# A decoder layer on eight cores: quantised codes in quarters, a last layer norm that only centres, fewer idle products, and a new order of the vector work ahead of the FFN

## The diff under test

- The codes are made, transposed and copied in four quarters of 256 columns where there were two halves of 512. ScalarE copies all four quarters of the transposed codes (before, each of ScalarE and VectorE copied a half). The first product of the codes is spread between the transposes.
- The last layer norm takes off the mean alone, while ScalarE takes the square root; the factor 1/deviation is put into the silu (`scale=`) and into the silu-up product.
- The products of ones behind the code products are 38 and no longer 65.
- The table load of the silu stands behind the two copies of `x3T_hi` and no longer ahead of them.
- VectorE: `x3T_lo` stands ahead of the row constant, of `a_lo` and of the third quarter of a weight split; `a_lo` (the low half of the low rank input's weights) moved to there from its place ahead of the residual; the low half of the low rank input (`t_st`) stands ahead of the two additions of the constant to the residual; the silu-up product of block 0 stands between the two low halves of up's next chunks, one split earlier than before.

```diff
@@ -125,7 +125,7 @@
 COLUMN_SLOT = 42
 KEY_SLOTS = QUARTERS * NG
 NSLOT = 44
-WARM = (140, 20, 65)
+WARM = (140, 20, 38)
 def at_slot(i, lag):
@@ -363,8 +363,9 @@
     a_turned, a_hi_made, a_lo_made = sem("a_turned"), sem("a_hi_made"), sem("a_lo_made")
     col_done, col_made = sem("col_done"), sem("col_made")
     code_affine, code_scaled, coded = sem("code_affine"), sem("code_scaled"), sem("coded")
-    code_turned, q1_out = sem("code_turned"), [sem("q1_out0"), sem("q1_out1")]
+    code_turned, q1_out = sem("code_turned"), sem("q1_out")
     row_done, prod_done = sem("row_done"), sem("prod_done")
+    x3_scaled = sem("x3_scaled")
     x3_turned, x3_hi_made, x3_lo_made = sem("x3_turned"), sem("x3_hi_made"), sem("x3_lo_made")
     ga_hi, ga_lo, t_done, t_hi, t_lo = (sem(n) for n in ("ga_hi", "ga_lo", "t_done", "t_hi", "t_lo"))
     gb_hi, gb_lo, db_hi, db_lo = sem("gb_hi"), sem("gb_lo"), sem("db_hi"), sem("db_lo")
@@ -727,24 +728,38 @@
             keep_warm(WARM[1], 2)
-            for h in range(2):
-                pe.wait_ge(coded, h + 1)
-                for k in range(KCH):
-                    last = pe.transpose(bank[6 + h][:, :].bitcast(BF16)[:, k * P:(k + 1) * P],
-                                        code[:, (KCH * h + k) * P:(KCH * h + k + 1) * P], ident_b[:, :])
+            def turn_codes(i):
+
+                pe.wait_ge(coded, i + 1)
+                wait(pe, q1_out, i - 1)
+                for k in range(2 * i, 2 * i + 2):
+                    last = pe.transpose(bank[6 + i % 2][:, :].bitcast(BF16)[:, k % 2 * P:(k % 2 + 1) * P],
+                                        code[:, k * P:(k + 1) * P], ident_b[:, :])
                 last.then_inc(code_turned, 1)
-            for h in range(2):
-                for half in range(2):
-                    if h == 0:
-                        pe.wait_ge(q1_out[half], 1)
-                    if (h, half) == (0, 1):
-                        for k in range(NK):
-                            last = pe.matmul(bank[6][:, 0:2], q1T[:, k, :], ones[:, 0:2], start=(k == 0), stop=(k == NK - 1))
-                        last.then_inc(row_done, 1)
-                    for k in range(KCH * half, KCH * (half + 1)):
-                        last = pe.matmul(bank[C_BANK[h]][:, :], q1T[:, k, :], q2[:, k, h * HALF:(h + 1) * HALF],
-                                         start=(k == 0), stop=(k == NK - 1))
-                last.then_inc(prod_done, 1)
+
+            def code_product(i, h):
+
+                pe.wait_ge(q1_out, i + 1)
+                for k in range(2 * i, 2 * i + 2):
+                    last = pe.matmul(bank[C_BANK[h]][:, :], q1T[:, k, :], q2[:, k, h * HALF:(h + 1) * HALF],
+                                     start=(k == 0), stop=(k == NK - 1))
+                if i == 3:
+                    last.then_inc(prod_done, 1)
+
+            turn_codes(0)
+            turn_codes(1)
+            code_product(0, 0)
+            turn_codes(2)
+            code_product(0, 1)
+            turn_codes(3)
+            code_product(1, 0)
+            code_product(2, 0)
+            code_product(3, 0)
+            for k in range(NK):
+                last = pe.matmul(bank[6][:, 0:2], q1T[:, k, :], ones[:, 0:2], start=(k == 0), stop=(k == NK - 1))
+            last.then_inc(row_done, 1)
+            for i in range(1, 4):
+                code_product(i, 1)
             keep_warm(WARM[2], 7)
@@ -1033,15 +1048,21 @@
             root(3, KC)
-            for h in range(2):
+            def column_copy(h):
                 act.wait_ge(col_done, h + 1)
                 nc.scalar.activation(colsum[:, h * HALF:(h + 1) * HALF], bank[SUM_BANK[h]][:, :], ACT.Copy).then_inc(col_made, 1)
+
+            column_copy(0)
             act.wait_ge(code_affine, 1)
             cols = slice(HALF, D)
             nc.scalar.activation(xn[:, cols], bank[Y_BANK[1]][:, :], ACT.Identity, scale=CSC, bias=CBI).then_inc(code_scaled, 1)
-            act.wait_ge(code_turned, 1)
-            nc.scalar.activation(q1T[:, 0:KCH, :], bank[6][:, :].bitcast(BF16)[:, 0:HALF].rearrange("p (k t) -> p k t", k=KCH),
-                                 ACT.Copy).then_inc(q1_out[0], 1)
+            for i in range(4):
+                act.wait_ge(code_turned, i + 1)
+                nc.scalar.activation(q1T[:, 2 * i:2 * i + 2, :],
+                                     bank[6 + i % 2][:, :].bitcast(BF16)[:, 0:2 * P].rearrange("p (k t) -> p k t", k=2),
+                                     ACT.Copy).then_inc(q1_out, 1)
+                if i == 0:
+                    column_copy(1)
             act.wait_ge(a_loaded, 16)
             nc.scalar.activation(a_hi[:, :, :], a_raw[:, :, :], ACT.Copy).then_inc(ga_hi, 1)
             split_high(NATT + 3)
@@ -1057,11 +1078,11 @@
             root(4, KC + 1)
-            nc.scalar.activation(warm[:, 0:1], warm[:, 1:2], ACT.Silu)
             for h in range(2):
                 act.wait_ge(x3_turned, h + 1)
                 nc.scalar.activation(x3T_hi[:, KCH * h:KCH * (h + 1), :],
                                      bank[4 + h][:, :].rearrange("p (k t) -> p k t", k=KCH), ACT.Copy).then_inc(x3_hi_made, 1)
+            nc.scalar.activation(warm[:, 0:1], warm[:, 1:2], ACT.Silu)
             lora_high(0)
             split_high(NATT + 4)
             act.wait_ge(t_done, 1)
@@ -1072,7 +1093,10 @@
                 act.wait_ge(used, used_count(GATE[b] + 1))
                 wait(act, hid_made, b)
                 n = block_width(b)
-                nc.scalar.activation(sil[:, 0:n], bank[gate_bank(b)][:, 0:n], ACT.Silu).then_inc(sil_made, 1)
+                if b == 0:
+                    act.wait_ge(x3_scaled, 1)
+                nc.scalar.activation(sil[:, 0:n], bank[gate_bank(b)][:, 0:n], ACT.Silu,
+                                     scale=rstd[:, KC + 1:KC + 2]).then_inc(sil_made, 1)
             def hidden_high(b):
                 act.wait_ge(h_turned, b + 1)
@@ -1180,7 +1204,7 @@
             def norm_stats(n, src, h):
                 return nc.vector.bn_stats(stats[:, n, h, :], src[:, h * HALF:(h + 1) * HALF])
-            def norm_root(k, n, m=1, factor=1.0):
+            def norm_root(k, n, m=1, factor=1.0, meanwhile=None):
                 at = slice(n, n + m)
@@ -1188,6 +1212,8 @@
                     last = nc.vector.bn_aggr(mv[:, i, :], stats[:, i, :, :].rearrange("p h c -> p (h c)"))
                 last.then_inc(ln_var, 1)
                 dve.wait_ge(ln_var, k)
+                if meanwhile:
+                    meanwhile()
                 nc.vector.tensor_scalar(shift[:, at], mv[:, at, 0], -1.0, None, ALU.mult)
                 link(nc.vector.tensor_scalar(var[:, at], mv[:, at, 1], EPS, None, ALU.add))
                 dve.wait_ge(ln_dev, k)
@@ -1214,6 +1240,12 @@
                     cols = slice(h * HALF, (h + 1) * HALF)
                     nc.vector.tensor_scalar(dst[:, cols], src[:, cols], mv[:, n, 0:1], rstd[:, n:n + 1],
                                             ALU.subtract, ALU.mult).then_inc(ln_x[0], 1)
+
+            def centre(n, dst, src):
+                for h in range(2):
+                    cols = slice(h * HALF, (h + 1) * HALF)
+                    nc.vector.tensor_scalar(dst[:, cols], src[:, cols], mv[:, n, 0:1], None,
+                                            ALU.subtract).then_inc(ln_x[0], 1)
             def x_low(t):
                 for h in range(2):
@@ -1421,11 +1453,11 @@
             link(norm_step(n2, CSC))
             nc.vector.scalar_tensor_tensor(out=CBI, in0=shift[:, n2:n2 + 1], scalar=CSC, in1=Z1,
                                            op0=ALU.mult, op1=ALU.add).then_inc(code_affine, 1)
-            for h in range(2):
-                cols = slice(h * HALF, (h + 1) * HALF)
-                if h == 0:
-                    dve.wait_ge(code_affine, 1)
-                    link(nc.vector.tensor_scalar(xn[:, cols], bank[Y_BANK[0]][:, :], CSC, CBI, ALU.mult, ALU.add))
+            dve.wait_ge(code_affine, 1)
+            for i in range(4):
+                cols = slice(i * HALF // 2, (i + 1) * HALF // 2)
+                if i < 2:
+                    link(nc.vector.tensor_scalar(xn[:, cols], bank[Y_BANK[0]][:, cols], CSC, CBI, ALU.mult, ALU.add))
                 else:
                     dve.wait_ge(code_scaled, 1)
                 link(nc.vector.tensor_scalar(xn[:, cols], xn[:, cols], 0.0, QMAX, ALU.max, ALU.min))
@@ -1436,17 +1468,9 @@
             for h in range(2):
                 cols = slice(h * HALF, (h + 1) * HALF)
                 dve.wait_ge(col_made, h + 1)
-                if h == 1:
-                    dve.wait_ge(code_turned, 2)
-                    nc.vector.tensor_copy(q1T[:, KCH:NK, :],
-                                          bank[7][:, :].bitcast(BF16)[:, 0:HALF].rearrange("p (k t) -> p k t", k=KCH)
-                                          ).then_inc(q1_out[1], 1)
                 ins = nc.vector.scalar_tensor_tensor(out=xres[:, cols], in0=colsum[:, cols], scalar=S12D1, in1=bank[Y_BANK[h]][:, :],
```

(30 more changed lines are left out.)

## What the kernel has to compute

```python
x = x + attn(layernorm(x), Wq, Wk, Wv, Wo)              # 32 heads of 32, rotary, softmax over 512 keys
x = x + xattn(layernorm(x), ctx, s1, z1, s2, z2)
x = x + ffn(layernorm(x), gate_w, up_w, down_w, gate_a, gate_b, up_a, up_b, down_a, down_b)

def xattn(x1, x2, ...):                                 # fake_quant(x, s, z) = (clip(round(x/s + z), 0, 255) - z) * s
    return fake_quant(x1, s1, z1) @ fake_quant(x2, s2, z2)

def ffn(x, ...):                                        # D = 1024, hidden 2752, rank 16
    gate = x @ gate_w.T + (x @ gate_a.T) @ gate_b.T
    up   = x @ up_w.T   + (x @ up_a.T)   @ up_b.T
    h = silu(gate) * up
    return h @ down_w.T + (h @ down_a.T) @ down_b.T
```

## Where the time went without the edit

| | us |
|---|---|
| median of 3 runs | 302.55 (301.84 to 315.32) |
| the profiled execution's own time | 302.31 |
| its span on the slowest core (0) | 300.5 (all cores 298.6 to 300.5) |
| TensorE busy in the span | 280.6 (93%) |
| VectorE busy | 244.5 (81%) |
| ScalarE busy | 192.9 (64%) |
| stretch 180.00 to 188.00: TensorE busy | 6.83 of 8.00 |
| stretch 188.00 to 195.50 | 7.12 of 7.50 |
| stretch 195.50 to 205.00 | 9.49 of 9.50 |
| stretch 205.00 to 216.00 | 10.47 of 11.00 |
| stretches 216 to 230, 230 to 245, 245 to 260, 260 to 275, 275 to 290 | all of each |

### Its profile

The page is one execution under the profiler, slowest core; times in us unless marked ns, Lnnn a source line. Parts: engine busy times, 40 slices in busy tenths (PEclk is TensorE's granted clock), DMA queues, the critical chain, the costliest instruction groups (busy, mean ns, idle before and its releaser), DMA issues.

```text
span 300.5 us, 4754 instructions; the slowest of 8 cores (298.6 to 300.5 us)
## 1 busy us (share of the span) xinstructions
PE 280.6 (93%) x1823; PEld 232.3 (77%) x1825; DVE 244.5 (81%) x351; ACT 192.9 (64%) x270; POOL 54.4 (18%) x38
## 2 busy tenths in 40 slices
PE   8798999999988999898888998999999999999994
PEld 8786888888857877776765664788788898988993
DVE  2696898764678999988989868899989998987922
ACT  1424956768847747856867765477677887866510
POOL 0092082033101110844852000000000000000000
PEclk9999999999999999999997999999999999999999
DMA  6989359583964031049059999946999999990002
GB/s 161 304 289 355 113 160 301 183 261 111 224 232 140 2 85 57 1 130 254 3 149 294 333 296 316 343 148 209 309 336 311 366 341 299 355 308 7 0 2 70
DMA packets 16662, 61.29 MB, mean 204 GB/s; under 512 B 1440, under 2 KB 6240, under 8 KB 12544
## 3 DMA queue, kind: packets, MB, share of 16 engines
q1 hardware_dynamic: 16640, 60.99, 64.0%
HBM read 60.46 MB, written 0.52 MB: 203 GB/s over the span
## 4 chain that ended last, share of the span: by engine, by line
PE 63%; DVE 24%; DMA 4%; issue 3%; POOL 3%; ACT 1%; SPq 1%; ACTq 0%; DVEq 0%
PE bank L508 31%; PE bank L822 11%; PE bank L547 8%; DMA base_raw<-watt 4%; PE bank L578 3%; POOL k_rot L1136 3%; DVE pT_lo L1290 2%; DVE ext_lo L1168 2%; PE bank L627 2%; PE bank L588 2%; DVE base_lo L1176 2%; DVE k_rot L1252 1%; DVE bank L1259 1%; DVE base_lo L1168 1%; DVE neg_max L1285 1%
## 5 line engine op out<-in xcount | busy, mean ns | idle before, releaser
L1168 DVE TENSOR_TENSOR ext_lo<-ext_raw,w_hi 128x2048 fp32r<-128x2048 f32 (+2 forms) x19 | 42.5, 2242 | 5.4 <-ACT w_hi L894 5.2
L894 ACT ACTIVATE w_hi<-base_raw 128x2048 fp32r<-128x2048 f32 (+1 forms) x20 | 38.3, 1922 | 12.4 <-DMA base_raw<-watt 6.4
L1168 DVE TENSOR_TENSOR base_lo<-base_raw,w_hi 128x2048 fp32r<-128x2048 f32 (+1 forms) x18 | 41.1, 2292 | 4.9 <-ACT w_hi L894 4.5
L894 ACT ACTIVATE w_hi<-ext_raw 128x2048 fp32r<-128x2048 f32 (+2 forms) x19 | 35.7, 1879 | 6.7 <-PE bank L789 3.7
L956 ACT ACTIVATE prob<-bank,neg_max 128x512 f32<-128x512 f32 x32 | 22.1, 691 | 14.7 <-DVE neg_max L1285 14.7
L508 PE MATMUL bank<-w_hi,x3T_hi 128*128 128x512 f32 (+1 forms) x88 | 24.0, 394 | 0.3 <-ACT x3T_hi L1063 0.3
L508 PE MATMUL bank<-w_hi,xT_hi 128*128 128x512 f32 x80 | 22.0, 397 | 1.7 <-DVE w_hi L1366 1.7
L508 PE MATMUL bank<-w_hi,x3T_lo 128*128 128x512 f32 (+1 forms) x88 | 23.4, 388 | 0.0
L1290 DVE SCALAR_TENSOR_TENSOR pT_lo<-bank,pT_hi 128x512 f16<-128x512 f32 x32 | 21.7, 682 | 2.1 <-ACT pT_hi L962 2.0
L1285 DVE TENSOR_REDUCE neg_max<-bank 128x1 f32<-128x512 f32 x32 | 21.2, 682 | 2.6 <-PE bank L578 2.6
L962 ACT ACTIVATE pT_hi<-bank 128x512 f16<-128x512 f32 x32 | 19.1, 598 | 6.3 <-PE bank L588 6.0
(11 more groups left out here) (190 smaller groups left out, 624.4 us busy)
## 6 DMA issues: line engine op xcount, KB each, us to landing
base_raw<-watt SPq DMA_DIRECT2D x12, 1024.0 KB, 9.8
ext_raw<-wgu SPq DMA_DIRECT2D x12, 1024.0 KB, 10.8
base_raw<-wgu SPq DMA_DIRECT2D x8, 1024.0 KB, 11.7
ext_raw<-wdown SPq DMA_DIRECT2D x7, 1040.0 KB, 11.4
base_raw<-wdown SPq DMA_DIRECT2D x4, 1040.0 KB, 12.1
c_raw<-ctx SPq DMA_DIRECT2D x8, 512.0 KB, 7.9
base_raw<-watt SPq DMA_DIRECT2D x8, 512.0 KB, 8.3
gb_raw<-gu_b SPq DMA_DIRECT2D x5, 384.0 KB, 9.3
```

The lines of the kernel that those rows point to most:

```text
L894: nc.scalar.activation(w_hi[:, c % NW, 0:width(c)], raw(c)[:, 0:width(c)], ACT.Copy).then_inc(w_hi_made, 1)
L1168: nc.vector.tensor_tensor(low(c)[:, 0:n], raw(c)[:, 0:n], w_hi[:, c % NW, 0:n].bitcast(F32), ALU.subtract).then_inc(low_made["V"], 1)
```

## On the chip

Change in run time: -0.51%.

| | before | after |
|---|---|---|
| median of 13 runs each, side by side | 303.28 us | 301.27 us |
| time after over time before | | 0.9949 (95% interval 0.9932 to 0.9966) |
| spans of the eight cores in the profiled execution | 298.6 to 300.5 us | 295.9 to 300.0 us |
| last scalar step ahead of the codes to last add of the output, all eight cores | 113.31 to 113.33 us | 111.64 to 111.67 us |

The account below looks back on a forecast made before the run. TensorE was taken to wait for a once-run chain, then be busy nearly to the end, VectorE tight behind it. Statistics 0.3 us and centring 1.3 us earlier make 1.6 us: 302.55 to 300.9 us, range 300.0 to 302.2.

Parts of the forecast that it names:

- In quarters the last code comes 0.8 us later, fewer products stand behind it, statistics end 0.3 us earlier: Codes ahead of the last norm: last code 0.8 us later, eight products behind it instead of twelve, statistics 0.3 us earlier.
- 38 products of ones take 2.2 us and end in time: TensorE behind the code products: 65 products of ones take 3.79 us, 38 take 2.2 and end near 192.3, in time.
- Centring instead of normalising gives 1.3 us: Last norm: centring can start 0.25 us behind the aggregate's result, where normalising took 1.54 us: 1.3 us less.
- The table load had ended in time, so nothing is counted for moving it: ScalarE's copies no longer stand behind a table load, but it had ended in time: no gain counted.
- The silu-up product comes 1.9 us earlier and holds nothing back: VectorE's queue in the FFN: `a_lo` adds 0.96 us, one 2.2 us split leaves; first silu-up product 1.9 us earlier, delaying nothing.
- The low half of the low rank input may cost 0.3 us: Low half of the low rank input: comes within 0.3 us of when it is wanted, and may cost that.
- The strongest way to no gain, VectorE's queue giving it all back: VectorE's queue with `a_lo` makes TensorE wait for `a_lo`, `t_st` and later low halves; all gain returned, 302.5 us.

## Review

### Why the prediction was right

The kernel got 1.5 us faster (0.9949 of the time before, interval 0.9932 to 0.9966), where 1.6 us less and no difference beyond 2% had been forecast; its median is 301.27 us, and 300.9 within 300.0 to 302.2 had been forecast. From the last scalar step ahead of the codes to the last add of the output, here called the tail, it takes 111.65 us where it took 113.32, on every core.

**The main cause** is that the last layer norm no longer waits for the square root, together with an order of VectorE's work that lets this gain through. The values are centred 0.24 us behind the start of the aggregate (the step that makes mean and variance), where normalising started 1.54 us behind it. With the full normalisation put back alone, the tail took 112.75 us, 1.10 us more, on seven cores, and 113.83 us on the eighth, where TensorE's granted clock fell to 0.50.

By itself the norm's part gives less. The kernel before with this part alone (centring, 38 idle products of ones in place of 65, the table load of the silu moved) started its FFN 1.36 us earlier, but its tail was 112.81 us, only 0.51 us less. With VectorE's new order added to that, and nothing else, the tail was 111.82 us: 0.99 us more are kept. The quarters of the codes give the last 0.17 us. The order pays little without the norm's part. Of the 0.57 us that the kernel with the full normalisation still gains, the traces put 0.18 to the codes and 0.19 to the steps of the norm; 0.20 are left for the order (an estimate, by difference).

Three edits are conditions of the gain:

- The idle products. With 65 in place of 38, TensorE came to the transposes of the norm 1.12 us late, and the tail took 112.73 us, 1.08 us more. This and the norm's 1.10 us are the same microsecond: the transposes start 10.25 us behind the last scalar step ahead of the codes in this kernel, and 10.30 us behind it with the full normalisation.
- The silu-up product (silu of the gate times up, of the FFN's first block, which TensorE transposes next). With it put back one split later in VectorE's queue, TensorE waited 2.62 us for it. The tail took 113.85 us on one core and 115.4 us on the seven where the clock fell to 0.50 or 0.51, and the kernel was slower than before (1.0061). This is the price in a queue that also holds `a_lo`, the low half of the low rank input's weights. In the kernel with the norm's part alone, `a_lo` stood ahead of the norm and the silu-up product in its late place, and TensorE waited 0.65 us.
- The table load of the silu, behind ScalarE's copies of the transposed norm. Leaving it in its old place was not run. An estimate from the trace after: ScalarE's root ends at 193.91 us, the load and its step take 1.50 us, and the first copy starts at 194.86, so the copies would come near 0.6 us later.

Step by step:

- *In quarters the last code comes 0.8 us later, fewer products stand behind it, statistics end 0.3 us earlier.* The last code came 0.82 us later, as forecast. The products that stand behind the copy of the last codes were eight and no longer twelve, but four more now fill the wait for this copy. The net gain was mis-sized: 0.18 us between the two traces, and 0.17 us when the halves were put back alone. The later codes are the cost of small steps: a clamp of 256 columns takes 0.29 us and one of 512 takes 0.43 us (0.42 in some rows), two thirds of the time for half of the work. The Trainium skill, "VectorE: DVE Perf Modes", in its section on the TRN2 errata, says that each VectorE instruction on SBUF sources pays a fixed extra latency, and advises tiles of at least 512 elements. The trace agrees on a fixed cost: 256 more columns add 0.14 us, so about 0.15 us of each clamp do not depend on its size (an estimate from the two durations). But the edit of the quarters as a whole still wins its 0.17 us, since TensorE's products start between the transposes.
- *38 products of ones take 2.2 us and end in time.* They took 2.29 us, and the transposes then waited 0.22 us for VectorE and not for them. This was right.
- *Centring instead of normalising gives 1.3 us.* From the aggregate to the last norm's values it fell from 1.54 to 0.24 us, 1.30 us, and the FFN's first product started 1.53 us earlier, counted from the last scalar step ahead of the codes (1.6 forecast). This was right.
- *The table load had ended in time, so nothing is counted for moving it.* ScalarE's copies were indeed not held by it before, and the sum holds, since centring goes round the root's steps wherever the load stands. But the load had another cost. Beside it VectorE took 0.39 us from the reciprocal to its next step, and 0.20 us with the load moved and the normalisation put back. So once the load is moved, normalising costs only 1.35 us, and centring is worth 1.10 us of tail and not 1.30. That the load is what slowed VectorE's step was not tried alone. The Trainium skill, "ScalarE activation tables: per-element evaluation and per-set limits", in its section "What a function is on this engine", gives 1283 ns for a table load; the trace agrees with 1.28 us.
- *The silu-up product comes 1.9 us earlier and holds nothing back.* This was mis-sized. VectorE started it 1.73 us earlier and ended it 1.67 us earlier, as the step with the factor takes 0.75 us and not 0.69. Its transposes started 1.67 us earlier and still waited 0.44 us (0.53 before). VectorE was still the engine that came last there. With `a_lo` (0.96 us) out of this queue and back ahead of the residual, the wait went away but the norm came 0.68 us later, and the tail took 111.74 us, 0.09 us more than with the change. So moving `a_lo` was close to neutral.
- *The low half of the low rank input may cost 0.3 us.* It cost nothing: it ended at 203.06 us, and its reader started at 203.25.
- *The strongest way to no gain, VectorE's queue giving it all back,* did not happen, but it was the right danger. With the norm's part alone 0.85 of 1.36 us were given back, 0.67 of them by the time of the low rank products, where the low half of the norm's transposes (`x3T_lo`) stood behind a split. With the silu-up product late, all was given back and more.

That the sum met the measurement so closely is in part luck. At the FFN's first product 0.07 us less was gained than forecast: the codes gave 0.12 us less, and the way from the norm's values to this product became 0.05 us shorter. From there to the transposes of the silu-up product 0.14 us were gained that the forecast did not count, and the loss of up to 0.3 us did not come. So the forecast of 1.6 met 1.67 us.

### What to carry to other kernels

When a chain that runs once gets shorter, follow its lead through the queue of every engine behind it: here 1.36 us of earlier start were worth 0.51 us, and 1.50 us once VectorE's order was changed to deliver first what TensorE wants first. Re-tune the idle products that bridge the gap in the same edit; left at their old number they ate 1.08 us. And if the spans of cores scatter by more than the change is worth, measure from an instruction just ahead of the changed part to one near the end: it told 0.1 us apart where the runs' ratio could not tell 0.17.

### What was unexpected about the hardware

- **A wait can cost more than its length.** With the silu-up product late, TensorE waited 2.60 to 2.65 us at the same place on all eight cores. The granted clock then fell to 0.50 or 0.51, the lower of the two levels of TensorE's clock (1.2 of 2.4 GHz), on seven cores and stayed at 1.00 on one; the fall added 1.5 us. With the full normalisation put back, TensorE waited 1.38 or 1.39 us on all eight cores, behind 38 idle products and ahead of the short gap of the copies. There the clock fell on one core of eight and added 1.08 us to that core, the slowest. With `a_lo` back ahead of the residual the wait at that place was 0.89 us, and all eight tails lie between 111.73 and 111.77 us. Each of the three is one execution. The Trainium skill, "TensorE: Matmul & The Clock Gate", section "What's actually happening", says that the throttled state is the default and activity releases it, and that the monitor runs free of the kernel, so that the point of the transition varies. The trace agrees that the same wait is followed by a fall on some cores and not on others.
- **Much of the scatter between cores lies ahead of the change.** In the trace after, core 0 reaches the last scalar step ahead of the codes at 181.26 us and core 1 at 185.04 us; core 1 had a granted clock of 0.91 from 120 to 140 us and 0.83 from 160 to 170, where core 0 had 1.00. From there to the last add both take 111.65 us. The rest of the scatter is the end: the span ends 3.1 to 4.8 us behind the start of the last add.
- **A table load of ScalarE stood beside a slower step of VectorE**: 0.39 us from the reciprocal to the next step with the load running and 0.20 us without. That the load is the cause was not tried alone.
